# Attention score rows as padded float32 projections on four 32-row tiles, with nine score blocks of four heads by 512

### Which function is being tuned?

```python
def taylor_feature_map(x):
    x2 = x[..., :, None] * x[..., None, :]
    off, diag = x2[..., IU, JU], jnp.square(x)
    return jnp.concatenate([jnp.ones_like(x[..., :1]), x / RRD, diag / (RD * R2), off / RD], axis=-1)
q, k, v = ...                                  # hidden_states @ Wq.T, Wk.T, Wv.T, by heads
q, k = taylor_feature_map(q), taylor_feature_map(k)
kv = jnp.cumsum(k[..., None, :] * v[..., :, None], axis=2)
y = jnp.einsum('bhtD,bhtdD->bhtd', q, kv)
denom = jnp.sum(q * jnp.cumsum(k, axis=2), axis=-1, keepdims=True) + EPS
return (y / denom) @ Wo.T
x = _layernorm(x + attention)                  # then the recurrence, and so on
```

### What was edited?

The weights of Q and K arrive as padded matrices, 32 columns for a head: a zero column, 16 features, 15 zero columns. One projection of 128x1024 for Q and one for K then gives a group's four heads in place, in float32; ScalarE adds the row of ones (and the scale) to Q, VectorE to K, straight from PSUM into `q_rows` and `k_rows`. The split into two parts, the way through DRAM and its transfers are gone. The scores of four heads are four float32 matmuls on four 32-row tiles. The 20 blocks become nine quads of four heads by 512 columns, each over two PSUM tiles, each squared by ScalarE in two instructions of 128x1024; VectorE and GpSimd square nothing. Diagonal parts are masked by five instructions a group. Values and the first scores no longer wait for all batches' projections.

```diff
-        wq = sb("wq", [C, HEADS * FEAT])
-        wk = sb("wk", [C, HEADS * FEAT])
+        num, den, rec = keep["num"], keep["den"], keep["rec"]
+
+        x_T = sb("x_T", [C, NB * T])
+        wq_rows, wk_rows = sb("wq_rows", [C, GROUPS, P]), sb("wk_rows", [C, GROUPS, P])
         wv = sb("wv", [C, C])
         wv_strips = sb("wv_strips", [C, GROUPS, P])
         causal = sb("causal", [P, P])
         count = sb("count", [P, NT])
-
-        STAGES = 2
-        hi, lo = ([sb(f"{n}{k}", [P, T], F32R) for k in range(STAGES)] for n in ("hi", "lo"))
-
-        ROWS = 1 + 3 * FEAT
-        TILE_ROWS = P // 2
-        row_tiles = [slice(n * TILE_ROWS, n * TILE_ROWS + ROWS) for n in range(2)]
-        q_rows, k_rows = ([sb(f"{n}_rows{k}", [P, HPG // 2, T], F32R) for k in range(2)] for n in "qk")
-        probs = [sb(f"probs{n}", [P, HPG, T - min(TILE_ORDER[n::RING]) * P]) for n in range(RING)]
+        row_ones = sb("row_ones", [P, 1])
+
+        row_tiles = [slice(STRIP * h, STRIP * (h + 1)) for h in range(HPG)]
+        q_rows, k_rows = ([sb(f"{n}_rows{k}", [P, T]) for k in range(2)] for n in "qk")
+        probs = [sb(f"probs{n}", [P, HPG, BANK]) for n in range(RING)]
...
-        tiles = slots + [sums]
...
 
-        tile = lambda i: TILE_ORDER[i]
-        width = lambda i: T - tile(i) * P
-        halves_of = lambda i: [a for a in range(HALVES) if tile(i) * P < (a + 1) * BANK]
-        from_of = lambda i, a: max(tile(i) * P, a * BANK)
-        width_of = lambda i, a: (a + 1) * BANK - from_of(i, a)
-        ALL, EVEN, ODD = slice(0, HPG), slice(0, HPG, 2), slice(1, HPG, 2)
-        BLOCKS = [(i, a, heads) for i in range(NT) for a in halves_of(i)
-                  for heads in ((ALL,) if width_of(i, a) <= BANK // 2 else (EVEN, ODD))]
-        N_BLOCKS = len(BLOCKS)
+        QUADS = (((0, 0, 512),), ((1, 128, 256), (3, 384, 128), (1, 384, 128)), ((4, 512, 512),), ((0, 512, 512),),
+                 ((2, 256, 256), (6, 768, 256)), ((1, 512, 512),), ((2, 512, 512),), ((3, 512, 512),),
+                 ((5, 640, 256), (7, 896, 128), (5, 896, 128)))
+        DIAGONALS = (1, 2, 1, 0, 2, 0, 0, 0, 2)
+        N_QUADS = len(QUADS)
         N_GROUPS = NB * GROUPS
...
-        SHARED = lambda g: () if g % GROUPS == NORM_GROUP else (10, 15)
-        shared_to = lambda g, m: sum(len(SHARED(n)) for n in range(g)) + sum(n in SHARED(g) for n in range(m + 1))
...
+        USERS = [("q", 0), ("k", 0), ("values", 0)]
         for g in range(N_GROUPS):
-            for m in range(N_BLOCKS):
-                USERS += [("block", N_BLOCKS * g + m), *jobs_after(g, m)]
+            quad = lambda q: [("quad", (g, q, pair)) for pair in range(HPG // 2)]
+            USERS += [*quad(0), *(("out", b) for b in finished_batch(g)), *quad(1), *(("q", n) for n in next_rows(g)), *quad(2),
+                      *quad(3), *(("values", b) for b in next_batch(g)), *quad(4), *quad(5),
+                      *(("k", n) for n in next_rows(g)), *quad(6), *(("before", 0) for _ in range(g == 0)), *quad(7), *quad(8),
+                      *(("turn", b) for b in finished_batch(g))]
...
+            sp.dma_start(row_ones[:, :], io["row_ones"]).then_inc(w_in, LOADED)
+            sp.dma_start(wk_rows[:, :, :], io["wk_rows"]).then_inc(k_in, LOADED)
+            sp.dma_start(wv[:, :], io["wvT"]).then_inc(k_in, LOADED)
             sp.dma_start(keep["real"][:, :], io["real"]).then_inc(keep["real_in"], LOADED)
-            sp.dma_start(wq[:, :], io["wqT"]).then_inc(w_in, LOADED)
...
-            def parts_to_dram(n):
-                sp.wait_ge(split, n + 1)
-                for part, buf in enumerate((hi, lo)):
-                    sp.dma_start(parts[n, part], buf[n % STAGES][:, :].bitcast(F32)).then_inc(parts_out[n % STAGES], LOADED)
-
-            def rows(g):
-
-                b, gi = divmod(g, GROUPS)
-                if g < 2:
-                    sp.wait_ge(ones_set, 2 * (g + 1))
-                PAIR = HPG // 2 * FEAT
-                for k, (stacked, twice, once) in enumerate(((q_rows, (0, 1), 2), (k_rows, (1, 2), 0))):
-                    n = N_PARTS * b + 2 * (gi // 2) + k
-                    sp.wait_ge(parts_out[n % STAGES], 2 * LOADED * (n // STAGES + 1))
-                    for pair in range(2):
-                        here = slice(HPG * FEAT * (gi % 2) + PAIR * pair, HPG * FEAT * (gi % 2) + PAIR * (pair + 1))
-                        low, high = (parts[n, part, here].rearrange("(h f) t -> f h t", f=FEAT) for part in (1, 0))
-                        rows_of = lambda blk, count=1: slice(pair * TILE_ROWS + 1 + FEAT * blk, pair * TILE_ROWS + 1 + FEAT * (blk + count))
-                        for blk in twice:
-                            sp.dma_start(stacked[gi % 2][rows_of(blk), :, :].bitcast(F32), high).then_inc(rows_in[gi % 2], LOADED)
-                        sp.dma_start(stacked[gi % 2][rows_of(once), :, :].bitcast(F32), low).then_inc(rows_in[gi % 2], LOADED)
-
...
-            def project(out, n):
-                b, part = divmod(n, N_PARTS)
-                unit, k = divmod(part, 2)
+            def project_q(n):
+                b, gi = divmod(n, GROUPS)
+                slot_free(pe, "q", n)
+                out = slot_of("q", n)
+                if gi == 0:
+                    pe.wait_ge(x_in[b], LOADED)
                 for a in halves:
-                    mm = nc.tensor.matmul(out[:, a], (wk if k else wq)[:, unit * P:(unit + 1) * P],
-                                          x_T[:, b * T + a.start:b * T + a.stop], start=True, stop=True)
-                mm.then_inc(projected, 1)
-
-            pe.wait_ge(w_in, 2 * LOADED)
...
+            def project_k(n):
+                b, gi = divmod(n, GROUPS)
+                slot_free(pe, "k", n)
+                out = slot_of("k", n)
+                for a in halves:
+                    mm = nc.tensor.matmul(out[:, a], wk_rows[:, gi, :], x_T[:, b * T + a.start:b * T + a.stop], start=True, stop=True)
+                mm.then_inc(rows_projected, 1)
...
+            def score(g, q):
+
+                for pair in range(HPG // 2):
+                    slot_free(pe, "quad", (g, q, pair))
+                if q == 0:
+                    pe.wait_ge(q_done, g + 1)
+                    pe.wait_ge(k_done, g + 1)
+                to = 0
+                for tile, start, width in QUADS[q]:
+                    for h in range(HPG):
+                        pair, bank = divmod(h, 2)
+                        out = slot_of("quad", (g, q, pair))
+                        mm = nc.tensor.matmul(out[:, bank * BANK + to:bank * BANK + to + width], k_rows[g % 2][row_tiles[h], tile * P:(tile + 1) * P],
+                                              q_rows[g % 2][row_tiles[h], start:start + width], start=True, stop=True)
+                    to += width
+                mm.then_inc(scores_ready, 1)
+
+            def add_values(g, q):
+
+                gi = g % GROUPS
+                if q == 0:
+                    pe.wait_ge(strips_done, g + 1)
+                if g >= 1 and q in (0, 2):
+                    pe.wait_ge(sums_read[q // 2], g)
+                if DIAGONALS[q]:
+                    pe.wait_ge(masked, masks_to(g, q))
                 else:
-
-                    pe.wait_ge(x_scanned, 2 * NB)
-                    for gi in range(GROUPS):
-                        mm = nc.tensor.matmul(out[:, gi * NB * NT:(gi + 1) * NB * NT], wv_strips[:, gi, :], x_before[:, :],
-                                              start=True, stop=True)
-                mm.then_inc(projected, 1)
-            for use in range(len(PROJECTIONS) - len(tiles), len(PROJECTIONS)):
-                tile_read(pe, use)
-
-            def score(g, m):
-                i, a, heads = BLOCKS[m]
-                gi, keys = g % GROUPS, slice(tile(i) * P, (tile(i) + 1) * P)
-                queries = slice(from_of(i, a), (a + 1) * BANK)
-                slot = slot_of("block", N_BLOCKS * g + m)
-                slot_free(pe, "block", N_BLOCKS * g + m)
-                if m == 0:
-                    pe.wait_ge(rows_in[gi % 2], ROW_DMAS * LOADED * (g // 2 + 1))
-                for one_of, h in enumerate((0, 1) if heads == ALL else (heads.start,)):
-                    for n, rows in enumerate(row_tiles):
-                        to = n * BANK + one_of * (BANK // 2)
-                        mm = nc.tensor.matmul(slot[:, to:to + queries.stop - queries.start], k_rows[gi % 2][rows, h, keys],
-                                              q_rows[gi % 2][rows, h, queries], start=True, stop=True)
...
-            def add_step(g, i, a):
-
-                gi, j = g % GROUPS, tile(i)
-                lo_ = j * P
-                if i == 0:
-                    pe.wait_ge(strips_done, g + 1)
-                if i == 0 and g >= 1:
-                    pe.wait_ge(sums_read[a], g)
-                last = last_block(i, a)
-                if last in MASKED:
-                    pe.wait_ge(probs_ready, masked_to(g, last))
-                else:
```

(291 more changed lines are left out.)

252 lines of the change are left out of this document (69 added, 183 removed).

### What does the profiler show before the change?

How to read it: one execution, slowest core, us unless ns; L and a number is a source line. 1 busy time by engine, 2 the same in 40 slices (tenths; PEclk the granted TensorE clock), 3 DMA queues, 4 the chain that set the end, 5 groups by cost and what they waited for, 6 DMA issues and landing times. The chain is left out here.

```text
span 572.3 us, 10567 instructions; the slowest of 8 cores (562.3 to 572.3 us)
## 1 busy us (share of the span) xinstructions
PE 504.9 (88%) x3500; PEld 275.1 (48%) x3500; DVE 408.4 (71%) x982; ACT 444.5 (78%) x756; POOL 178.0 (31%) x223
## 2 busy tenths in 40 slices
PE   4854999999999999999999998994899999995775
PEld 1621333333344333343334344453688788884554
DVE  2512466457878488875887759648799999987676
ACT  1443899999988999989998953953599899984564
POOL 9000122002221022210222101105676676756334
PEclk9957999999999999999999998997699999997898
DMA  7999888888988879888795137000000000000000
GB/s 193 228 138 223 206 176 173 174 130 166 177 167 154 141 170 200 174 114 178 106 146 72 19 69 241 2 1 0 0 2 2 2 1 2 1 2 1 0 2 18
DMA packets 22264, 56.76 MB, mean 99 GB/s; under 512 B 6209, under 2 KB 8642, under 8 KB 21954
## 3 DMA queue, kind: packets, MB, share of 16 engines
q1 hardware_dynamic: 22178, 56.03, 49.7%
q10 hardware_dynamic: 32, 0.07, 0.1%
HBM read 34.84 MB, written 17.04 MB: 91 GB/s over the span
## 5 line engine op out<-in xcount | busy, mean ns | idle before, releaser
L576 ACT ACTIVATE att_probs<-att_slot 128x1024 f32<-128x1024 f32 (+2 forms) x296 | 255.8, 986 | 20.4 <-PE att_slot L435 19.0
L473 PE MATMUL att_sums<-att_probs,att_v_strips 128*32 128x512 f32 (+3 forms) x1536 | 153.5, 498 | 0.0
L435 PE MATMUL att_slot<-att_q_rows,att_k_rows 49*128 49x512 f32 (+3 forms) x768 | 120.1, 400 | 17.4 <-DMA att_k_rows<-parts 7.6
L738 DVE SCALAR_TENSOR_TENSOR att_probs<-att_probs,att_causal 128x256 f32<-128x256 f32 x192 | 100.2, 559 | 31.5 <-ACT att_probs L576 31.2
L435 PEld LDWEIGHTS att_slot<-att_q_rows,att_k_rows 49*128 49x128 f32 x768 | 60.1, 189 | 129.9 <-ACT att_probs L576 82.1
L841 POOL TENSOR_TENSOR att_probs<-att_probs 128x1024 f32<-128x1024 f32 (+1 forms) x24 | 44.2, 1841 | 228.2 <-DVE att_probs L732 228.2
L473 PEld LDWEIGHTS att_sums<-att_probs,att_v_strips 128*32 128x32 f32 x1536 | 34.7, 109 | 49.7 <-issue 31.8
L646 DVE SCALAR_TENSOR_TENSOR att_lo<-att_slot,att_hi 128x1024 fp32r<-128x1024 f32 x16 | 19.6, 1224 | 36.8 <-ACT att_hi L561 36.8
L732 DVE COPY att_probs<-att_slot 128x1024 f32<-128x1024 f32 (+1 forms) x24 | 22.9, 955 | 23.5 <-PE att_slot L435 23.5
L561 ACT ACTIVATE att_hi<-att_slot 128x1024 fp32r<-128x1024 f32 x16 | 16.4, 1025 | 28.9 <-PE att_slot L391 17.3
L707 DVE TENSOR_TENSOR y_strips<-att_sums,att_before 128x512 f32<-128x512 f32 x32 | 21.9, 688 | 13.6 <-PE att_sums L473 13.6
(11 more groups left out here) (253 smaller groups left out, 864.4 us busy)
## 6 DMA issues: line engine op xcount, KB each, us to landing
att_q_rows<-parts SPq DMA_DIRECT2D x96, 128.0 KB, 4.4
att_k_rows<-parts SPq DMA_DIRECT2D x96, 128.0 KB, 7.0
parts<-att_hi SPq DMA_DIRECT2D x16, 512.0 KB, 4.2
parts<-att_lo SPq DMA_DIRECT2D x16, 512.0 KB, 6.0
den<-in_xT SPq DMA_DIRECT2D x4, 512.0 KB, 8.2
rec_x_in_tok<-in_x SPq DMA_DIRECT2D x4, 512.0 KB, 6.6
num<-y_strips SPq DMA_DIRECT2D x63, 32.0 KB
den<-y_strips SPq DMA_DIRECT2D x63, 32.0 KB
```

The source lines that it names most:

```text
L435: mm = nc.tensor.matmul(slot[:, to:to + queries.stop - queries.start], k_rows[gi % 2][rows, h, keys], q_rows[gi % 2][rows, h, queries], st ...
L473: mm = nc.tensor.matmul(sums[STRIP * h:STRIP * h + STRIP, from_:to], v_strips[:, j, HPG * gi + h, :], probs[i % RING][:, h, from_ - lo_:to ...
L576: nc.scalar.activation(probs_of(m), scores_of(g, m), ACT.Square).then_inc(squared, 1)
L738: nc.vector.scalar_tensor_tensor(diag, diag, 1.0, causal[:, None, :].to_broadcast([P, n_heads_of(m), P]), ALU.add, ALU.mult).then_inc(prob ...
```

### What were the times without the change?

| | us |
|---|---|
| time, median of 3 runs (lowest to highest) | 574.73 (570.39 to 576.33) |
| span of the profiled execution (slowest core; all cores 562.3 to 572.3) | 572.3 |
| PE busy | 504.9 (88%) |
| weight loads busy (PEld) | 275.1 (48%) |
| VectorE (DVE) busy | 408.4 (71%) |
| ScalarE (ACT) busy | 444.5 (78%) |
| GpSimd (POOL) busy | 178.0 (31%) |

### Faster or slower?

The edit cost 16.9% of the run time.

The changed kernel takes 671.56 us (median of 4 runs, 671.14 to 671.86) against 575.17 before: a ratio of 1.169, 95% interval 1.163 to 1.175. Some executions had the cores of one die or both at a lower granted clock and took longer (697.92 us in the experiment with shorter values' matmuls, 661.38 and 705.07 us in the one without K's projections, 585.67 us for the kernel before); the times here leave them out.

The account below looks back on a forecast made before the run. The prediction took ScalarE's squares to bound the attention stage. Squares +47 us, start -20 us and stops +5 us gave +32 us on the kernel before (575.17 us): 606 us forecast, range 588 to 632.

Parts of the forecast that it names:

- The start: Start of attention: with rows made straight from PSUM, the first square comes near 14 us with few gaps after; -20 us.
- The squares: Attention stage: all squares return to ScalarE, 288 at 1.05 us each, 302 us against 255.8 before; +47 us.
- ScalarE's stops: Attention groups: ScalarE idles where a projection or output product sits between two quads; beyond the present idle time, +5 us.
- the matmuls have slack: Attention stage: PE shows as busy all the time, but its starts wait for ScalarE's squares; no size given.
- the 0.9 us that I gave to a set of score matmuls: Quad behind K's projection, every group: ScalarE idles for one set of score matmuls, about 0.9 us, some 15 us in all.
- The warning of over 640 us: Score quads: if float32 row tiles run one after another, about 0.5 us a matmul, PE bounds each quad; over 640 us.

### Why the prediction had the direction and missed the size

The main cause of the 96 us: ScalarE squares the scores of a quad (four heads by 512 columns, over two of the three PSUM tiles that go round) while TensorE computes the next quad's. A quad of float32 scores lasts 1.14 us and stands in a loop with these squares that the three tiles can't hide. In the 15 groups behind the first, ScalarE was busy for 94% of 266.7 us before; now it is idle for 99.4 of 379.6 us. The same kernel with float32r scores did these groups in 324.7 us. With the matmuls of probabilities times values cut from 1.07 to 0.41 us a quad instead, the kernel still took 665.96 us of 671.56; with a quad made to wait for one square more and no work added, 766.23 us.

The prediction was 606 us (588 to 632), the sum of three terms.

- **The start, forecast at -20 us: near.** The first square started at 16.1 us instead of 35.0, and group 0 ended 13 to 15 us earlier. Between 3 and 6 us were lost again in group 0, where TensorE waits for VectorE's sums over all inputs and ScalarE stops for 7.83 us; this is read from the trace and was not tried by a run.
- **The squares, forecast at +47 us: too high.** They are busy 279.1 us against 255.8, +23. I took 288 squares at 1.05 us each, 302 us. One lasts 1.02 us, but two back to back take 1.94 us and eight 7.44, so the next starts after 0.92 us. I had set a sum of durations against a busy time that counts such overlaps once: in the kernel before, 296 squares of 0.986 us on average add up to 292 us and were busy for 255.8. With all squares put on ScalarE, the kernel before took 584.07 us instead of 576.05, only 8 us more.
- **ScalarE's stops, forecast at +5 us: the step that failed.** In the 15 groups idle time rose by 82.1 us. The forecast had a stop only where a projection sits between two quads, "about 0.9 us" at K's, and none at the others. Measured were 0.38 to 0.65 us at seven quads of a group (48 us in 15 groups), 0.99 us behind Q's projection (15 us) and 2.05 behind K's (31 us), where TensorE has the projection and a quad's values to do first. Leaving out K's projections of 14 groups gave back 24 us.
- **The loop was not followed.** I wrote that PE's starts "hang on those squares, so the matmuls have slack". TensorE did have slack, 0.22 us a quad, but its latency had none: with two of three tiles a quad, scores can begin only when the first square of the quad before is done, and have the second square's time to finish. From the start of that square to the scores it takes 1.17 us, the scores 1.14, and 0.06 until the next square: 2.37 us, above the 1.94 of the squares. Even the 0.9 us that I gave to a set of score matmuls would make this loop 2.1 us (an estimate from the same rows).
- **The float32 scores were taken as too short.** A set of them lasts 1.14 us, not 0.9. I also read the mean of one record of the values' matmuls, 0.498 us, as that of a float32 matmul, but that row counts 1536 records for 768 matmuls in the program: a float32 matmul is two. Four heads by 512 take 1.14 us in float32 on four row tiles and 0.50 in float32r. The Trainium skill, FP8 and Floating Point Precision, TensorE Precision Notes, says that true FP32 makes four passes through the array; the traces show two records and the two durations, not the passes themselves.
- **The warning of over 640 us** rested on row tiles running one after another. They do run together: eight records in 1.14 us, while four records of a projection over the whole array take 1.98. That the time passed 640 us all the same was luck.

With float32r scores six of eight cores took 612.1 to 615.3 us, near the 606 forecast, but by luck as well. ScalarE's idle time in the 15 groups was then 35 us above the kernel before where +5 was forecast, and its squares 15 us above where +47 was (270.9 us busy). What makes up all of the 52.6 us that ScalarE is still idle there was not tried. Two parts show in the trace: 1.41 us behind K's projection, and 0.81 us at the quad ahead of it, where TensorE had stood 1.34 us for a mask of VectorE.

### What carries over to other kernels?

Ask of a ring of buffers (here three PSUM tiles that go round) not only whether each engine has time to spare, but how long the loop is: from the start of the consumer to the release, the producer's full latency, and back. If the loop is longer than the consumer's work, the difference is lost at each turn: 2.37 us against 1.94 here. Making a third task faster does not give it back. Large units that take two of three buffers leave overlap for only half a unit; this is worked out from the loop, and smaller units were not run.

Count records against instructions as written before using a matmul's mean. Here float32 has two records for one matmul and float32r one, and the printed type does not tell them apart. And set a sum of durations only against another sum of durations, since a group's busy time counts overlaps once.

### What was not expected of the hardware?

- Shortening TensorE's other work by 0.66 us a quad (1.07 to 0.41) changed a 2.37 us period by at most 0.01. At such a quad a PE that shows 93% busy over the 15 groups was not what bound.
- Four float32r score matmuls by 512 on four row tiles take 0.50 us from first start to last end; four float32 ones 1.14; four bfloat16 values' matmuls on four column tiles 0.41.
- ScalarE's 128x1024 instructions overlap their neighbours by 0.10 us (1.02 each, eight in 7.44).
